# Attention with two score steps and then two value steps in TensorE's order

## The diff under test

At every odd step n the plan now has S(n-1), S(n), V(n-2), V(n-1), where it had S(n-1), V(n-3), S(n), V(n-2). The last two value steps of the first chunk stay where they were, and the last step of all follows alone. Slots, rings, the waits of each instruction and all arithmetic stay as they are; the other engines follow the same list for their own order.

```diff
@@ in attention_plan()
         plan.append(("S", n))
-        if n >= LAG and n - LAG not in (last0 - 1, last0):
-            plan.append(("V", n - LAG))
+        if n % 2:
+            plan += [("V", m) for m in (n - 2, n - 1) if m >= 0 and m not in (last0 - 1, last0)]
...
-    for n in range(len(steps) - LAG, len(steps)):
+    for n in range(len(steps) - 1, len(steps)):
         plan.append(("V", n))
```

## What the kernel has to compute

```python
xn = layernorm(x)
q, k, v = xn @ Wq + bq, xn @ Wk + bk, xn @ Wv + bv       # 16 heads, 4 groups, 16 wide
q_r = rope(q / (norm(q) + 1e-6) * alpha * sqrt(16)); k_r = rope(k / (norm(k) + 1e-6))
scores = einsum('bhtd,bhsd->bhts', q_r, k_r) / sqrt(16)
attn = softmax(where(causal, scores, -inf))
y = einsum('bhts,bhsd->bhtd', attn, v) @ Wo + bo
gate, up = split(xn @ ternary(w_gate_up).T)
out = x + y + rms_norm(silu(gate) * up) @ ternary(w_proj).T
```

## The kernel as it stood

| | before |
|---|---|
| median of 3 runs | 479.3 us (478.13 to 480.5) |
| span of the profiled execution | 478.5 us |
| TensorE matmuls busy | 438.8 us, 92% |
| ScalarE busy | 341.2 us, 71% |
| VectorE busy | 307.3 us, 64% |
| GpSimd busy | 159.6 us, 33% |
| exps (L534), 320 | 262.1 us |
| score matmuls (L1031), 640 | 150.0 us |
| value matmuls (L1048), 1280 | 150.5 us |

### One profiled run, no edit

One profiled execution on the slowest core, in us unless ns is written; L12 is line 12 of the kernel. 1 busy time (PEld: TensorE's weight loads), 2 busy tenths in 40 slices (PEclk: granted clock), 3 DMA queues, 4 the chain that ended last, 5 costly groups with the idle time before them and its releaser, 6 DMA issues.

```text
span 478.5 us, 7892 instructions
## 1 busy us (share of the span) xinstructions
PE 438.8 (92%) x3044; PEld 183.6 (38%) x3044; DVE 307.3 (64%) x575; ACT 341.2 (71%) x456; POOL 159.6 (33%) x215
## 2 busy tenths in 40 slices
PE   3897367989999999999999999999999989999995
PEld 3564332514234324222333422222223355665654
DVE  3999987771993535999134389939331285757675
ACT  1363067675997895989878798989998755556561
POOL 3559538804421205040202013020100236464462
PEclk9799599979999999999999999999999999999999
DMA  6400001000000000011000011202000000011011
GB/s 215 88 1 1 0 3 45 33 14 1 23 23 23 15 11 1 22 45 46 23 1 25 0 46 35 75 2 66 1 24 0 1 23 1 7 39 46 1 44 44
DMA packets 15561, 13.34 MB, mean 28 GB/s; under 512 B 6048, under 2 KB 12960, under 8 KB 15520
## 3 DMA queue, kind: packets, MB, share of 16 engines
q1 hardware_dynamic: 14272, 12.20, 8.2%
q10 hardware_dynamic: 1248, 0.59, 0.4%
HBM read 6.50 MB, written 2.10 MB: 18 GB/s over the span
## 4 chain that ended last, share of the span: by engine, by line
PE 68%; DVE 13%; ACT 11%; POOL 3%; issue 3%; DMA 1%; POOLq 0%; DVEq 0%; ACTq 0%
PE pp L1048 24%; PE pp L1031 21%; PE pp L1094 11%; ACT probs L534 11%; PE pp L1110 5%; PE pp L962 3%; PE pp L995 3%; POOL probs L468 2%; DVE qs L662 1%; DMA x<-in_L_attn_x_dram 1%; DVE stats L581 1%; DVE stacks L312 1%; PE pp L1077 1%; PE pp L1067 1%; DVE probs L795 1%
## 5 line engine op out<-in xcount | busy, mean ns | idle before, releaser
L534 ACT ACTIVATE probs<-pp 128x1024 f32<-128x1024 f32 (+3 forms) x320 | 262.1, 913 | 47.2 <-PE pp L1031 45.2
L1031 PE MATMUL pp<-stacks 99*128 99x512 bf16 (+3 forms) x640 | 150.0, 353 | 6.9 <-DVE stacks L312 3.4
L1048 PE MATMUL pp<-probs,vst 128*32 128x512 f32 (+3 forms) x1280 | 150.5, 543 | 3.8 <-POOL probs L468 3.6
L468 POOL TENSOR_SCALAR_AFFINE_SELECT probs<-probs 128x256 f32<-128x256 f32 x128 | 66.4, 532 | 249.0 <-ACT probs L534 247.7
L1031 PEld LDWEIGHTS pp<-stacks 99*128 99x128 bf16 x640 | 47.7, 98 | 143.2 <-ACT probs L534 94.4
L487 POOL TENSOR_TENSOR probs<-probs 128x512 f32<-128x512 f32 x28 | 42.7, 1526 | 35.7 <-ACT probs L554 35.5
L1094 PE MATMUL pp<-xh,qkv 128*128 128x512 f16 x128 | 48.5, 379 | 1.4 <-DVE probs L890 1.4
L1048 PEld LDWEIGHTS pp<-probs,vst 128*32 128x32 f32 x1280 | 25.4, 108 | 62.0 <-issue 26.7
L1094 PE MATMUL pp<-xl,qkv 128*128 128x512 f16 x128 | 48.5, 379 | 0.0
L545 ACT ACTIVATE probs<-pp 128x512 f32<-128x512 f32 x32 | 19.1, 598 | 30.3 <-PE pp L1094 30.1
L890 DVE TENSOR_TENSOR probs<-probs,pp 128x512 f32<-128x512 f32 x32 | 21.9, 685 | 20.3 <-ACT probs L545 17.4
(11 more groups left out here) (137 smaller groups left out, 414.0 us busy)
## 6 DMA issues: line engine op xcount, KB each, us to landing
x<-in_L_attn_x_dram SPq DMA_DIRECT2D x4, 512.0 KB, 9.8
w<-in_L_ffn_w_gate_up_dram SPq DMA_DIRECT2D x8, 256.0 KB, 2.7
ynum<-yraw SPq DMA_DIRECT2D x16, 128.0 KB, 2.8
yden<-yraw SPq DMA_DIRECT2D x16, 128.0 KB, 2.9
out_dram<-x SPq DMA_DIRECT2D x3, 512.0 KB, 3.0
w<-in_L_ffn_w_proj_dram SPq DMA_DIRECT2D x4, 256.0 KB, 2.7
out_dram<-x SPq DMA_DIRECT2D x4, 128.0 KB, 1.8
wqkv<-in_L_attn_Wq_dram ACTq DMA_DIRECT2D x1, 256.0 KB, 8.9
```

Source lines behind the costliest of these rows:

```text
L468: nc.gpsimd.affine_select(out=v, in_=v, compare_op=ALU.is_ge, fill=0.0, base=0, pattern=[[0, 2], [1, BLK]], channel_multiplier=-1).then_in ...
L534: nc.scalar.activation(probs_v[:, n % PRING, 2 * p:2 * p + 2, off:CH], pair(SLOT[("S", n, p)])[:, :, off:CH], ACT.Exp).then_inc(probs_read ...
L1031: ins = mm(pair(SLOT[u])[:, j, off:CH], kst[0:ROWS, g, BLK * s:BLK * (s + 1)], qst[0:ROWS, c % 2, RATIO * g + i, off:CH], start=True, stop ...
L1048: ins = mm(acc(i)[32 * g:32 * g + 32, off:CH], vst[:, s, g, :], probs_v[:, n % PRING, g, off:CH], start=s == 0, stop=n == LASTV[(c, i)])
```

## Expected

TensorE was taken as the limit where the change acts, with ScalarE close behind. 479.3 us before + 11 for full pairs + 6 for diagonal pairs + zero for the first chunk gave 496 us, 483 to 506 in 8 of 10 cases.

## On the chip

Change in run time: +6.7%.

The changed kernel takes 511.5 us (510.2 to 513.8, four runs) against 479.0 us: 1.067 times the time before, interval 1.063 to 1.071. That is 32.5 us more, where 17 were forecast; the time lies outside the range.

A forecast was written before the change was run, and what follows sets the result against it.

The forecast's parts named there:

- The slot wait and its round trip: Full pairs: the fourth score half waits for the first half's exp, so a pair takes 4.17 us, 0.23 more than before.
- The saved switch: TensorE in each pair: one of two switches back and forth between score and value matmuls goes, about 0.27 us each.
- 11 us for the 48 full pairs: Full pairs: each goes from 3.94 to 4.17 us, 0.23 more, which over 48 pairs gives 11 us.
- the first chunk, put at zero: Steps of the first chunk: no change in time, 0 us.
- 0.5 us for each later pass's diagonal, 6 us: Diagonal pairs of the 12 passes behind the first chunk: values wait for exp and masks, 0.5 us a pass, 6 us.
- The way to be faster: Most of 80 pairs: slot freed early, pair at ScalarE's 3.66 us, 0.28 less, kernel about 463 us; over 0.5% faster: 0.12.

## Looking back

### Why the prediction was right in direction and wrong in size

**Main cause.** The new order has two score steps, four halves, in a row on three PSUM slots, so the fourth half can't start until the exp of the first is done, and TensorE stands still for it. Score matmuls waited for exps 23.7 us (67 times) in the changed kernel and 2.0 us before. With this grouping kept but the values two and three steps behind their scores, in a `probs` ring of four steps, the kernel took 502.9 us against 480.3 for the old order with the same ring: about 23 us for the grouping alone. The second cause is that every other value step now follows its scores one step sooner, and waits for exps and masks: TensorE's waits for masks were 3.6 us before, 9.4 after, and none in that run. It adds the other 9 of the 32.5 us.

The two causes overlap, so this split holds only when the grouping is taken first. The old alternation with all values one step behind, in which no four halves stand together, took 502.6 us too, 22 more than before. And the changed kernel with its fourth half moved behind the first value step still took 509.2: its slot wait was gone (0.5 us), and its waits for masks had grown from 9.4 to 17.2 us. The idle time taken from one place came back at the other.

In what follows a pair is two steps, timed from its first exp to that of the next pair; a full pair stays off the diagonal, a diagonal pair has masks.

**The slot wait and its round trip** were forecast at 4.17 us a full pair: from the start of a score step to its exp (0.70 us), the exp (1.04), the fourth half with a switch of the kind of matmul (0.54), and two value steps with one switch saved (1.86). The chain of waits after shows 1.03 us of exp + 0.05 of issue + 0.60 of the fourth half + 1.85 of values + 0.55 of the next half + 0.08 of issue, which is 4.17 with rounding. This step held.

**The saved switch** was in the sum and is real: two value steps take 1.85 us in one block and 2.00 in two. The Trainium skill, page "TensorEngine Tiling (Array Packing)", section "Key Properties", says that a change of tiling mode drains TensorE. The trace agrees as far as it goes: the block that is not broken up by full-width score matmuls is 0.15 us shorter; whether a drain is the reason, no run here shows. The saving stands inside the 4.17 us and is less than what the fourth half's round trip adds, so the pair grew from 3.94 us all the same.

Three other terms of the forecast of 496 us were too small.

**First step that failed: 11 us for the 48 full pairs.** It set every pair of before at 3.94 us, read where TensorE was the limit. Passes open at 3.63, 3.61 and 3.80 us: the narrow value steps of the last diagonal leave TensorE ahead of ScalarE, which then sets the pace at 0.91 us per exp. The change takes that lead too, with 3.78 for the first pair and 4.17 from the second. Full pairs lost 16.0 us, or 18 against a run of the old order without the one pair that lay at a granted clock of 0.66 in the profiled run of before. The changed kernel's trace has such a pair as well, 4.75 us, at a granted clock of 0.79.

**Second, and the largest miss: the first chunk, put at zero without a reason.** It lost 7.4 us. It consists of diagonal steps alone. Its selects, the masks, took 616 ns each in the mean (656 before) and not the 470 of the late pass that the prediction read, and TensorE waited 6.4 us for masks there, 2.9 before. With the grouping but values two and three steps behind, the chunk took 34.7 us against 33.4, so most of its loss came with the shorter distance. With masks left out of both orders the new one still took 4.0 us more there (34.7 against 30.7), 2.9 of it in the first pass, where its granted clock was lower. The changed kernel's clock was lower in this chunk as well, 0.92 in the mean against 1.00. How much of the 7.4 us is masks and how much the clock stays open.

**Third: 0.5 us for each later pass's diagonal, 6 us.** It was 10.1 us, 0.84 a pass. The forecast charged these pairs for exps and masks only, but the slot wait is in them too: their fourth half waited up to 0.42 us. With masks left out of both orders the difference was still 5.7 us (90.6 against 84.9), and with the grouping but values two and three behind, where no mask was waited for, it was 9.4 (95.3 against 85.9).

Together 16.0, 7.4 and 10.1 make 33.5 us, where 11, 0 and 6 were forecast; between the first and the last exp of all, 32.9 us were measured.

**The way to be faster** was that the exp frees its slot behind the three other halves, and a pair falls to ScalarE's 3.66 us. No full pair did: the shortest took 3.78 us. In 41 of the 48 the fourth half waited for an exp. The seven others come right behind work that takes one of the three slots as well (a turn of queries and keys, or an output projection), and there the third half waited, 0.45 to 0.53 us, until VectorE had emptied that slot. The forecast had no such wait.

### What to carry to other kernels

Before grouping work to save switches, count the buffers against the group: a group that needs one buffer more than there are makes each period as long as the round trip through the consumer, and that trip is worked out from the start-to-start times in the timeline. Take the pace of before from all parts of a pass, since after a cheap stretch the engine that limits the steady period can be ahead, and for a while another sets the pace. Put no stage at zero without reading its own rows: here the stage that was put at zero was the largest miss. When one wait is removed and the time stays, look for the same microseconds in another wait before calling the first one harmless.

### What the runs showed of the hardware

Leaving the masks out made the kernel of before slower, 488.2 us against 480.3 (1.017, 1.014 to 1.021). With no selects to wait for, GpSimd adds the output bias at once, at the same time as VectorE copies the parts of queries and keys. Timeline of that run, GpSimd and then VectorE:

```profile
55.82 9.24 POOL L475 TENSOR_TENSOR x<-x,bo 128x1024 f32<-128x1024 f32 x4
...
54.94 7.91 DVE L668 COPY qs<-qs 128x256 bf16<-128x256 bf16 x6
62.77 3.64 DVE L629 TENSOR_TENSOR rb<-qkv 128x1280 f32<-128x1280 f32 x1
```

And VectorE in the kernel before, where GpSimd is idle at that time:

```profile
55.05 0.88 DVE L668 COPY qs<-qs 128x256 bf16<-128x256 bf16 x6
55.85 1.48 DVE L629 TENSOR_TENSOR rb<-qkv 128x1280 f32<-128x1280 f32 x1
```

The six copies take 7.91 us together instead of 0.88 and the product 3.64 instead of 1.48, while GpSimd's four adds take 2.31 us each, no more than one alone (2.35). That is 9 of the 11 us by which the first exp comes later. The Trainium skill, page "SBUF — State Buffer", section "SBUF: two separate sides", calls the port pair of the two engines an exclusive lock that one instruction holds to its end; the trace agrees, as only one of the two engines is held up and by whole adds: each of the last three copies takes 2.4 us and ends within 0.1 us of the end of an add.

The rest is TensorE's clock. It was idle for 10.5 us there, and its next 32 transposes took 3.65 us at a granted clock of 0.50, which is 1.2 GHz; in the kernel before the same 32 took 2.00 us at 1.00, 2.4 GHz. The windows of the run without masks (busy us and instructions of each engine, then the granted clock):

```profile
66.00:70.00 4.00, 0.00 (x0) 0.00 (x0) 3.01 (x3) 0.00 (x0) 0.00 (x0) 0.50 0.00 0
70.00:74.00 4.00, 3.65 (x32) 3.44 (x32) 1.39 (x3) 1.84 (x1) 0.00 (x0) 0.50 0.02 4
```

So two kernels without masks can be compared with each other from first exp to last, apart from the first pass, where the clock still differed, and not with the kernels that have them by their totals.
